# Three unused strips in SBUF that move M, W1 and W2's neighbours to other offsets

## The edit

Three SBUF tensors that nothing reads or writes are allocated: 288 bytes per partition ahead of `m_hi`, 448 ahead of `w1` and 288 ahead of `w2`, 1024 in all. No instruction, wait or size of a used tensor changes; the tensors behind each strip start at higher addresses.

```diff
         g_bias = sb("g_bias", [P, DC])
+
+        LINE = 512
+        sb("before_m", [P, 288 // 4])
         m_hi, m_lo = sb("m_hi", [P, DC, D], F32R), sb("m_lo", [P, DC, D], F32R)
         wv_hi, wv_lo = sb("wv_hi", [P, DC, DV], F32R), sb("wv_lo", [P, DC, DV], F32R)
+        sb("before_w1", [P, (LINE - 64) // 4])
         w1 = sb("w1", [P, DC, FF], F32R)
+        sb("before_w2", [P, 288 // 4])
         w2 = sb("w2", [P, FC, D], F32R)
```

## The computation

```python
# per core: x is (1024, 256), float32
qkv  = x @ W.T + b                      # W (768, 256)
attn = softmax(q @ k.T / 256, axis=queries)
x    = layernorm(x + attn @ v)
h    = gelu(x @ ternary(W1).T + b1)     # W1 (1024, 256)
x    = layernorm(x + h @ ternary(W2).T + b2)   # W2 (256, 1024)
# ternary(w): scale = mean|w|; clip(round(w / scale), -1, 1)
```

## Baseline

| what | before |
|---|---|
| time, median of 3 runs (lowest, highest) | 102.56 us (102.47, 102.73) |
| the profiled execution's own time | 102.45 us |
| its span, slowest core (all cores) | 100.7 us (99.5 to 100.7) |
| granted TensorE clock, mean of the slowest core | 0.992 |
| TensorE matmuls, busy | 94.7 us (94%), 543 instructions |
| TensorE weight loads, busy | 83.2 us (83%) |
| VectorE, ScalarE, GpSimd, busy | 77.6, 61.4, 35.8 us |

### Its profile

The page is one execution under the profiler, slowest core; times in us unless marked ns, Lnnn a source line. Parts: engine busy times, 40 slices in busy tenths (PEclk is TensorE's granted clock), DMA queues, the critical chain, the costliest instruction groups (busy, mean ns, idle before and its releaser), DMA issues.

```text
span 100.7 us, 1609 instructions; the slowest of 8 cores (99.5 to 100.7 us)
## 1 busy us (share of the span) xinstructions
PE 94.7 (94%) x543; PEld 83.2 (83%) x543; DVE 77.6 (77%) x169; ACT 61.4 (61%) x109; POOL 35.8 (36%) x68
## 2 busy tenths in 40 slices
PE   5997999999999999999999999999999999999930
PEld 5886998888888888888888889888888988899920
DVE  1228596897998999998939979779979778684770
ACT  5007719699997988779920426348998456852030
POOL 0001000100488443356701845972292251305250
PEclk9999999999999999999999999999999999999996
DMA  2989999940000000000000000000000001100223
GB/s 44 233 198 304 316 329 249 280 166 0 0 3 0 0 0 3 7 0 0 0 0 0 0 0 10 0 0 0 0 0 0 0 0 51 59 3 14 90 104 104
DMA packets 2456, 6.46 MB, mean 64 GB/s; under 512 B 272, under 2 KB 784, under 8 KB 2192
## 3 DMA queue, kind: packets, MB, share of 16 engines
q1 hardware_dynamic: 2448, 6.36, 20.7%
HBM read 5.31 MB, written 1.05 MB: 63 GB/s over the span
## 4 chain that ended last, share of the span: by engine, by line
PE 86%; DMA 6%; DVE 1%; ACT 1%; POOL 1%; issue 1%; SPq 1%; POOLq 1%; DVEq 0%; ACTq 0%
PE psum L224 59%; PE psum L375 13%; PE psum L374 6%; DMA p_f<-in_x_t 6%; PE psum L371 2%; PE psum L397 2%; PE psum L289 1%; PE psum L294 1%; PE psum L372 1%; SPq L198 1%; ACT xt_hi L484 1%; POOLq L42 1%; POOL rstd L905 1%; DVE stats L755 0%; DVE x L747 0%
## 5 line engine op out<-in xcount | busy, mean ns | idle before, releaser
L375 PE MATMUL psum<-v_hl,p_hi 128*128 128x512 f32 x56 | 20.0, 395 | 0.0
L535 ACT ACTIVATE x<-x,shift,rstd 128x256 f32<-128x256 f32 x11 | 6.6, 600 | 17.5 <-POOL shift L909 17.4
L374 PE MATMUL psum<-v_hl,p_lo 128*128 128x256 f32 x56 | 15.7, 280 | 0.0
L552 ACT ACTIVATE p_f<-psum,column 128x512 f32<-128x512 f32 x16 | 10.7, 687 | 3.3 <-PE psum L224 3.3
L224 PE MATMUL psum<-xt_hi,g_lo 128*128 128x512 f32 x32 | 12.6, 394 | 0.0
L224 PE MATMUL psum<-xt_hi,g_hi 128*128 128x512 f32 x32 | 12.5, 391 | 0.0
L224 PE MATMUL psum<-xt_lo,g_hi 128*128 128x512 f32 x32 | 12.5, 390 | 0.0
L375 PEld LDWEIGHTS psum<-v_hl,p_hi 128*128 128x128 f32 x56 | 10.5, 188 | 2.1
L728 DVE TENSOR_TENSOR p_lo<-p_f,p_hi 128x1024 fp32r<-128x1024 f32 x8 | 11.0, 1376 | 0.5 <-ACT p_hi L525 0.5
L905 POOL TENSOR_TENSOR rstd<-mean_var,neg_half 128x1 f32<-128x1 f32 x16 | 9.9, 617 | 3.7 <-DVE mean_var L759 3.7
L520 ACT ACTIVATE p_f<-psum,s_bias 128x1024 f32<-128x1024 f32 x8 | 8.9, 1114 | 3.7 <-DVE s_bias L720 3.7
(11 more groups left out here) (108 smaller groups left out, 224.3 us busy)
## 6 DMA issues: line engine op xcount, KB each, us to landing
tern_raw<-in_w_t SPq DMA_DIRECT2D x2, 1024.0 KB, 11.9
x<-in_x SPq DMA_DIRECT2D x2, 512.0 KB, 15.3
out<-x SPq DMA_DIRECT2D x3, 256.0 KB, 2.5
wqk<-in_w_qk SPq DMA_DIRECT2D x2, 257.0 KB, 3.4
p_f<-in_x_t SPq DMA_DIRECT2D x2, 256.0 KB, 6.3
p_f<-in_x_t SPq DMA_DIRECT2D x1, 512.0 KB, 7.7
wv_raw<-in_w_v SPq DMA_DIRECT2D x1, 256.0 KB, 7.0
out<-x SPq DMA_DIRECT2D x2, 128.0 KB, 1.9
```

The costliest lines, as they stand in the source:

```text
L374: nc.tensor.matmul(*low, start=False, stop=False)
L375: last = nc.tensor.matmul(*high, start=False, stop=j == TILES - 1)
L535: nc.scalar.activation(x1[:, i, :], x1[:, i, :], ACT.Identity, bias=shift[:, k:k + 1], scale=rstd[:, k:k + 1]).then_inc(normed_act, 1)
L552: nc.scalar.activation(h_f[:, u % RH, :], ps_h[u], ACT.Gelu, bias=b1_col[:, u % FC:u % FC + 1]).then_inc(gelu_done, 1)
```

## Measured

New time over old: 0.9955, so close to no change.

The change made the kernel 0.45% faster. In 22 runs each the median went from 102.75 to 102.19 us, and the ratio of after to before is 0.9955, with a 95% interval of 0.994 to 0.9969. The two medians are over all runs, some of them slow because cores of one die ran at a lower clock, while the ratio compares fast runs alone. On 102.56 us it gives 0.46 us (0.32 to 0.62), that is, 102.10 us. The prediction was 102.15 us, with a range of 101.8 to 102.6.

A forecast was written before the change was run, and what follows sets the result against it. The prediction took TensorE to bound the kernel, with 86% of the chain. Gains of 0.37 us (W1), 0.05 (wide M) and perhaps 0.05 (narrow M), summed as about 0.4, took 102.56 to 102.15 us, range 101.8 to 102.6.

The forecast's parts named there:

- TensorE sets the end, and a matmul costs the distance between starts.: Whole kernel: TensorE takes 86% of the chain that ended last; its matmuls follow at once, so distance between starts is cost.
- The sum.: W1, wide M and narrow M gains together: about 0.4 us off 102.56 us, giving 102.15 us.
- the first term: 64 wide W1 matmuls, once aligned, gain about 5.8 ns each, 0.37 us in all, where TensorE never idles.
- the third: 24 narrow M matmuls in the DMA-fed opening give perhaps another 0.05 us of gain.
- The price was read off the scores.: Score matmuls with G at 0 take 227.5 ns each, against 231.7 with M at 224 and 233.3 for W1 products.
- M's term of 0.05 us: 12 wide M matmuls in the G units, once aligned, gain 4.2 ns each.
- "The price of a stationary block that begins off the 512-byte line.": M and W1 matmuls: a stationary start off the 512-byte line costs 4.2 ns (M) or 5.8 ns (W1) each.
- The 24 narrow M products, "perhaps another 0.05" us of gain.: Narrow M matmuls in the DMA-fed opening: aligning M perhaps saves 0.05 us.
- The order of operands as a rival.: The 5 ns come from scores alternating G's halves, not addresses; time stays at 102.5 us; chance of within 0.3%: 0.32.
- The value products as a danger.: Value weights collide with stationary x; 48 value and the W1 matmuls lose up to 6 ns each: 103.2 us; slower 0.06.
- W2's products stay, as their offset stays.: W2 keeps its offset of 288 modulo 512 bytes, so its products stay at 117 ns each.

## Review

### Why the time came out as predicted, and what in the reasoning did not

The main cause, 0.30 of the 0.46 us: 64 matmuls of 512 columns, with W1 as the stationary operand and x1's transpose as the moving one, stand closer together when the two tensors start at the same place modulo 512 bytes. Before the change they lay 288 bytes apart by that count. Twelve of them in a row take 2.73 us instead of 2.80 us. The mean distance of all 64 went from 234.5 to 229.8 ns, 64 x 4.7 = 0.30 us. TensorE is full from 10 to 95 us of the span, so this moved the end.

Point by point:

- **TensorE sets the end, and a matmul costs the distance between starts.** Right. It holds 86% of the chain both before and after. The products whose operands moved against each other save 0.38 us between starts (W1's 0.30, M's wide ones 0.05, the value products 0.05, less 0.02 for eight narrow ones), and the measured ratio of 0.9955 gives 0.46 us on 102.56 us, with an interval of 0.32 to 0.62 that holds both.
- **The sum.** The prediction's three terms, 0.37 for W1, 0.05 for M's wide products and 0.05 for its narrow ones, add up to 0.47 us, and it took off about 0.4. That its 102.15 us lies so near the measurement is in part luck: the first term was too large, the third had the wrong sign where it can be read, and a gain of the value products was not in the sum.
- **The price was read off the scores.** The prediction took the 227.5 ns of the score products, whose operands start alike, as what W1's and M's products would come down to. Right in size: after the change, twelve W1 products in a row stand 227 ns apart. W1's term of 0.37 us was oversized, since the mean over all 64 fell by 4.7 ns and not 5.8, which is 0.30 us. M's term of 0.05 us was right (12 x 4.3 ns), though it was read from its first group of six alone, which fell by only 11 ns (1394 to 1383) where the second fell by 40 (1400 to 1360).
- **"The price of a stationary block that begins off the 512-byte line."** This step failed. After the change M and W1 start at 128 modulo 512 bytes in the compiled program, which is no 512-byte line either. When W1 stayed where it was before the change and only x1's transposes moved to start alike with it, twelve products took 2.73 us and the ratio was 0.9946 (0.9912 to 0.9979). When W1 stayed where the change put it and the transposes moved away, they took 2.80 us. For these products what counts is the distance between the two operands, not the address of one. Forecast and measurement agreed because in this change both readings move W1 to the same place, and that was luck. Nor is the 512 shown: the distances compared with equal starts are 32, 224 and 288 bytes, which a period of 64 bytes would sort in the same way. The low value weights hint at the shorter one: 256 bytes off, a multiple of 64, they stood at 119.5 ns, no worse than the high ones with equal starts (120.6 ns).
- **The 24 narrow M products, "perhaps another 0.05" us of gain.** This step failed in its sign where it can be read: the eight M matmuls of 256 columns with the low part of x's transpose got slower when their operands came to start alike, 117.4 to 119.9 ns, 0.02 us in all.
- **Equal starts are not the whole of it.** In the attention mixes the stationary and the moving tensor both start at 128 as well, before and after, and matmuls of 512 and 256 columns mostly alternate. Their 512-column matmuls still stand 232.8 ns apart in the mean (64 of them), as W1's did before the change. The 227 ns of equal starts is shown only where matmuls of 512 columns follow one another; no run moved the operands of the mixes.
- **The order of operands as a rival.** By it the scores were faster because they alternate G's two parts, which the W1 products do not do, and nothing would have moved. It falls: the order did not change in any of the kernels, and the time between starts did.
- **The value products as a danger.** Their weights came to start where x's transpose does, and the feared loss of up to 6 ns each did not come: 122.4 to 121.3 ns, 48 x 1.1 = 0.05 us gained. The high weights, whose tensor now starts exactly where x's transpose does, gained, 122.7 to 120.6 ns; the low ones, which went from 256 to 32 bytes off, rose from 119.5 to 121.1 ns (all four are means without the lowest and highest tenth).
- **W2's products stay, as their offset stays.** Right: 22 take 2.57 us and 2.58 before. That W2 stays apart from h keeps the gain. With W2 moved to start like h, its products took 120 ns instead of 117, which is 129 x 3.1 ns = 0.40 us, and the kernel took 102.57 us, a ratio of 0.9993 (0.9969 to 1.0018): most of what the change had brought was gone.

The time of the kernel with W1 alone moved to start like x1's transposes, 102.27 us with a ratio of 0.9976 (0.9947 to 1.0005), fits 0.30 us but does not separate it from nothing. The distances between starts do: twelve W1 products took 2.726 us on each of eight cores, against 2.798 or 2.799 us before.

What stays open is the mechanism. The trace shows weight loads of 188 ns running beside the matmuls, so the two operands are read in overlapping time. A conflict between those reads is a guess; no run here looked at it by itself. The Trainium skill, in "TensorE: Matmul & The Clock Gate", section "Step-by-step: what each phase is for", says that loading the next tile's weights takes no SBUF read bandwidth from the running matmul. No run here times a matmul without a load beside it, so this is neither confirmed nor refuted. What the runs do show is that placement alone moved a 512-column matmul between 227 and 233 ns and a 256-column one between 117 and 120 ns.

### What to carry to other kernels

When a stream of matmuls fills TensorE, compare the distance between starts across groups of the same shape; a group that is a few ns wider with no wait in it is worth a look at the addresses of its two operands. In this float32r kernel, starting at the same place modulo 512 bytes made the W1 and M products of 512 columns faster and the W2 and M products of 256 columns slower, against starts 32, 224 or 288 bytes apart. So each pair has to be tried for itself, and 32 bytes off counts as off for W1. Whether the number of columns is what turns the sign is not shown, as no run changed it alone, and the products of 258 columns with the high value weights got faster. An effect of 0.3% drowns in the scatter of times but is plain in the start times of eight cores, which agree to 1 or 2 ns over twelve matmuls.

### What the runs showed of the hardware that was not expected

- The distance between consecutive 512-column matmuls of W1 is 227 ns with operands that start alike modulo 512 bytes and 233 ns with 32 or 288 bytes between them, at a granted clock of 1.00 in that stretch. Which of the two tensors is moved to where the other starts makes no difference: 2.73 us for twelve either way.
- For h and W2, with 256 columns, the sign turns: starting alike, 119.8 ns; 288 bytes apart, 116.7 ns. The attention mixes, whose operands start alike and whose matmuls of 512 and 256 columns mostly alternate, take 232.8 and 117.4 ns on average.
- In a row of them a 512-column matmul takes 227 ns at best here. The Trainium skill, in "TensorE: Matmul & The Clock Gate", section "Back-to-back issue gap", gives N / 2.4 + 2.5 for an isolated one, an estimate of 215.8 ns for 512 columns, and about 131 ns as a sustained figure; the shortest distance behind any 512-column matmul of these traces is 224 ns, far from the second figure and 8 ns above the first.
